# Sorting edges by type: 96 of 392 columns placed by indirect transfers to a table in memory

### Which function is being tuned?

```python
def _L0_gnn_ref(x, edge_index, edge_type, weight, bias):
    row, col = (edge_index[0], edge_index[1])
    xt = jnp.einsum('ni,rio->rno', x, weight)            # 8 weights
    messages = xt[edge_type, col]
    out = jax.ops.segment_sum(messages, row, num_segments=num_nodes)
    return jax.nn.relu(out + bias)

def _L1_gnn_ref(feat, W_self, W_neigh, src, dst):
    h_sparse = _maxk(feat @ W_neigh, 32)                 # top 32 of each row
    summed = segment_sum(h_sparse[src], dst)
    return feat @ W_self + summed / max(degree, 1)

h = relu(layernorm(x)); x = x + _L0_gnn_ref(h, stack([src, dst]), edge_type, weight, bias)
h = relu(layernorm(x)); x = x + _L1_gnn_ref(h, W_self, W_neigh, src, dst)
```

### What does the change do?

VectorE writes the pairs (src + 1, dst + 1) of the first 96 columns to `pair_of` and their places to `place_i`. GpSimd issues 96 indirect transfers, each of 128 pairs of 8 bytes, to a table `pairs` of 51,200 pairs in memory, which a transfer at the start has filled with zeros. The table is read back in one transfer after all 96, TensorE turns it with eight transposes into PSUM banks 5 and 6, and VectorE merges it with the decoded banks by a maximum. The one-hots run over the other 296 columns, 74 batches in place of 98.

```diff
+SHARE = 96
+NBC = (TILES - SHARE) // B
...
+    pairs = nc.dram_tensor("pairs", [SLOTS * P, 2], F32).ap()
...
+        place_i = sb("place_i", [P, SHARE], I32)
+        pair_of = sb("pair_of", [P, SHARE, 2])
+        QP = SLOTS // 4
+        pair_back = view(zone_a, 0, [4, P * 2])
+        blank = view(zone_c, 6 * B * D, [SLOTS, 2])
...
 # sync queue, between the loads of the edges and the fill of agg
+            sp.wait_ge(blank_set, 1)
+            sp.dma_start(pairs.rearrange("(p t) k -> p t k", p=P), blank).then_inc(pairs_blank, 16)
 # sync queue, ahead of the store of bucket_rows
+            sp.wait_ge(pairs_put, 16 * SHARE)
+            sp.dma_start(pair_back[0:QP, :, :], pairs.rearrange("(c p r) k -> p c (r k)", c=4, p=QP)
+                         ).then_inc(pairs_back, 16)
             sp.wait_ge(rawf_done, 1)
 # GpSimd
+            nc.gpsimd.memset(blank, 0.0).then_inc(blank_set, 1)
...
+            wait_alone(pool, pairs_blank, 16)
+            wait_alone(pool, pairs_ready, 1)
+            for c in range(SHARE):
+                pool.indirect_dma_start(
+                    out=pairs[:, :], out_offset=bass.IndirectOffsetOnAxis(ap=place_i[:, c:c + 1], axis=0),
+                    in_=pair_of[:, c, :], in_offset=None,
+                ).then_inc(pairs_put, 16)
 
             pool.wait_ge(agg_set, 32)
 # VectorE
             slots_of_positions()
+            v.tensor_scalar(pair_of[:, :, 0], tab["src"][:, 0:SHARE], 1.0, None, ALU.add)
+            v.tensor_scalar(pair_of[:, :, 1], tab["dst"][:, 0:SHARE], 1.0, None, ALU.add)
+            v.tensor_scalar(place_i[:, :], pos[:, 0:SHARE], -1.0, None, ALU.add).then_inc(pairs_ready, 1)
...
-            pipeline(dve, NB, (one_hots, 0))
-            dve.wait_ge(hot_used, NB)
+            pipeline(dve, NBC, (one_hots, 0))
+            dve.wait_ge(hot_used, NBC)
...
             decode(bank[1][:, s], key0[:, s], SLOTS)
+            dve.wait_ge(pairs_turned, 1)
+            link(v.scalar_tensor_tensor(key0[:, s], bank[6][:, s], -1.0, key0[:, s], ALU.add, ALU.max))
             link(v.tensor_scalar_max(from0[:, s], key0[:, s], 0.0))
...
             decode(bank[0][:, s], key0[:, s], SLOTS)
+            link(v.scalar_tensor_tensor(key0[:, s], bank[5][:, s], -1.0, key0[:, s], ALU.add, ALU.max))
 # ScalarE
-            pipeline(act, NB, (slot_hots, 0))
+            pipeline(act, NBC, (slot_hots, 0))
 # TensorE
-            pipeline(pe, NB, (collect, 0))
+            pipeline(pe, NBC, (collect, 0))
+            pe.wait_ge(pairs_back, 16)
+            for k in range(2):
+                for c in range(4):
+                    last = nc.tensor.transpose(bank[5 + k][:, c * QP:(c + 1) * QP],
+                                               pair_back[0:QP, c, :].rearrange("p (r k) -> p k r", k=2)[:, k, :],
+                                               ident[0:QP, 0:QP])
+            last.then_inc(pairs_turned, 1)
```

More of the change, by code:

```diff
@@ L375, in graph_layers @@
         weights_in = sem("weights_in")
+        blank_set = sem("blank_set")
+        pairs_blank = sem("pairs_blank")
+        pairs_ready = sem("pairs_ready")
+        pairs_put = sem("pairs_put")
+        pairs_back = sem("pairs_back")
+        pairs_turned = sem("pairs_turned")
         own = sem("own")
@@ L850, in one_hots @@
                 wait_from(dve, slot_near, b - 1, b, 2)
-                v.tensor_copy(fields4[p][:, :, :], fields[:, bass.ds(b * B, B), :]).then_inc(fields_done, 1)
+                v.tensor_copy(fields4[p][:, :, :], fields[:, bass.ds(b * B + SHARE, B), :]).then_inc(fields_done, 1)
                 def of(k):
-                    return fields16[:, k - 1, bass.ds(b * B, B)].unsqueeze(1).to_broadcast([P, P, B])
+                    return fields16[:, k - 1, bass.ds(b * B + SHARE, B)].unsqueeze(1).to_broadcast([P, P, B])
                 v.tensor_tensor(one_row[p], iota4[:, :, :], of(SLOT_ROW), ALU.is_equal).then_inc(row_hot, 1)
@@ L883, in _ @@
             decode(bank[0][:, s], key0[:, s], SLOTS)
-            link(v.tensor_scalar(tmp_f[:, s], key0[:, s], 0.0, float(N + CODE), ALU.is_lt, ALU.mult))
+            link(v.scalar_tensor_tensor(key0[:, s], bank[5][:, s], -1.0, key0[:, s], ALU.add, ALU.max))
+            link(v.tensor_scalar(tmp_f[:, s], key0[:, s], 0.0, float(N + 1), ALU.is_lt, ALU.mult))
             link(v.tensor_tensor(key0[:, s], key0[:, s], tmp_f[:, s], ALU.add))
@@ L1427, in collect @@
                     first = isinstance(b, int) and b == 0 and j == 0
-                    final = isinstance(b, int) and b == NB - 1 and j == B - 1
+                    final = isinstance(b, int) and b == NBC - 1 and j == B - 1
                     for k, rows in enumerate((one_src, one_dst)):
```

### What does the profiler show before the change?

How to read it: one execution, slowest core, us unless ns; L and a number is a source line. 1 busy time by engine, 2 the same in 40 slices (tenths; PEclk the granted TensorE clock), 3 DMA queues, 4 the chain that set the end, 5 groups by cost and what they waited for, 6 DMA issues and landing times.

```text
span 3440.8 us, 65201 instructions
## 1 busy us (share of the span) xinstructions
PE 2600.2 (76%) x10740; PEld 1671.2 (49%) x10741; DVE 2807.7 (82%) x12128; ACT 2562.7 (74%) x7632; POOL 2439.1 (71%) x1732
## 2 busy tenths in 40 slices
PE   3667877777888888887777777777777757777777
PEld 2336756656666666665333333333333334545544
DVE  7776588887888888885899999999999965566566
ACT  4775567777666666664999999999999946666665
POOL 0006787888888888886788888888888855556664
PEclk8997888989999999998999999999999978888888
DMA  9703555665555555555454545445454447777776
GB/s 365 281 0 72 96 110 122 125 126 105 95 93 93 95 92 95 92 94 95 151 191 175 192 173 186 179 180 186 171 193 172 169 162 239 247 244 244 248 249 203
DMA packets 304527, 550.54 MB, mean 160 GB/s; under 512 B 31672, under 2 KB 200010, under 8 KB 304414
## 3 DMA queue, kind: packets, MB, share of 16 engines
q1 hardware_dynamic: 208798, 392.97, 32.7%
q0 software_dynamic: 95616, 156.31, 23.5%
HBM read 290.48 MB, written 258.68 MB: 160 GB/s over the span
## 4 chain that ended last, share of the span: by engine, by line
issue 26%; DVE 24%; PE 21%; POOL 14%; ACT 6%; DMA 4%; DVEq 2%; another core or an unknown queue 2%; POOLq 1%; ACTq 0%; SPq 0%
PE banks L1615 9%; DVE best L1164 6%; DVE w L1171 6%; DVE zone_c L1171 5%; POOL rows_in L660 5%; POOL agg L672 4%; PE banks L1515 3%; DMA rows_in<-in_x,gidx 3%; PE banks L1430 2%; POOL zone_c L705 2%; DVE zone_c L1200 2%; PE banks L1456 2%; PE banks L1526 2%; PE banks L1503 1%
## 5 line engine op out<-in xcount | busy, mean ns | idle before, releaser
L1587 PE MATMUL banks<-w,hT 128*128 128x512 f32 x1568 | 763.8, 644 | 248.6 <-ACT hT L1366 248.6
L672 POOL DMA_INDIRECT agg<-msg,sidx x400 | 655.1, 1638 | 142.2 <-issue 125.0
L660 POOL DMA_INDIRECT rows_in<-in_x,gidx x400 | 423.4, 1059 | 390.8 <-DVE gidx L882 258.4
L1587 PEld LDWEIGHTS banks<-w,hT 128*128 128x128 f32 x1568 | 312.5, 204 | 642.1 <-issue 503.4
L1615 PE MATMUL banks<-w,zone_c 128*128 x1568 | 465.6, 454 | 190.4 <-ACT zone_c L1394 58.9
L1200 DVE SCALAR_TENSOR_TENSOR zone_c<-banks,rdeg,zone_c 128x256 f32 x784 | 379.4, 484 | 269.1 <-issue 105.3
L739 POOL DMA_INDIRECT w<-hs,gidx x392 | 372.4, 950 | 249.6 <-issue 106.2
L1615 PEld LDWEIGHTS banks<-w,zone_c 128*128 128x128 f32 x1568 | 324.0, 224 | 332.3 <-issue 276.2
L1515 PE MATMUL banks<-w,hT 128*128 x1600 | 452.7, 408 | 20.6 <-issue 20.0
L1164 DVE MAX8 best<-zone_c 128x8 f32<-128x256 f32 x980 | 406.2, 676 | 7.6 <-ACT zone_c L1359 7.6
L1526 PE MATMUL banks<-msg,cross 128*128 128x256 f32 x798 | 271.3, 424 | 175.6 <-issue 104.7
(11 more groups left out here) (238 smaller groups left out, 6611.3 us busy)
## 6 DMA issues: line engine op xcount, KB each, us to landing
out_rows<-zone_c SPq DMA_DIRECT2D x196, 512.0 KB, 2.7
agg<-bias SPq DMA_DIRECT2D x2, 25344.0 KB, 97.5
zone_c<-agg SPq DMA_DIRECT2D x98, 512.0 KB, 6.1
hs<-zone_c SPq DMA_DIRECT2D x98, 512.0 KB, 3.6
zone_c<-out_rows SPq DMA_DIRECT2D x98, 512.0 KB
rows_in<-in_x SPq DMA_DIRECT2D x97, 512.0 KB, 5.3
keyrow<-key_rows SPq DMA_DIRECT2D x100, 160.0 KB
zone_c<-bucket_rows SPq DMA_DIRECT2D x28, 448.0 KB
```

The source lines that it names most:

```text
L660: pool.indirect_dma_start(out=rows_in[p][:, j, :], out_offset=None, in_=x[:, :], in_offset=bass.IndirectOffsetOnAxis(ap=gidx[p][:, j:j + 1 ...
L672: pool.indirect_dma_start(out=agg[:, :], out_offset=bass.IndirectOffsetOnAxis(ap=sidx[p][:, j:j + 1], axis=0), in_=msg[p][:, j * D:(j + 1) ...
L1587: last = mm(bank[4 + j][:, :], hT[p][:, c, j * P:(j + 1) * P], w1[:, c, :], start=(c == 0), stop=(c == KC - 1))
```

### What were the times without the change?

| what | before |
|---|---|
| time, median of three runs (lowest to highest) | 3437.91 us (3435.68 to 3438.82) |
| profiled execution, its time and its span | 3442.54 us, 3440.8 us |
| busy over the span: PE / DVE / ACT / POOL | 76% / 82% / 74% / 71% |
| granted TensorE clock, mean | 0.909 |
| 60 to 100 us: DVE, ACT, PE busy of 40 us; DMA share | 31.16, 31.02, 25.76 us; 1.05 |
| 100 to 150 us: DVE, ACT, PE, POOL busy of 50 us; DMA share | 39.16, 38.61, 32.60, 0.00 us; 0.96 |
| 150 to 200 us: DVE, ACT, PE, POOL busy of 50 us; DMA share | 39.19, 38.89, 31.77, 0.00 us; 0.00 |

### What was predicted before the run?

The pair stage's chain of batches was taken to bound the start: 24 x 2.23 = 53.4 us removed, some 3 us added, net gain 50 us if the table is back in time, hence 3388 us, range 3381 to 3415.

### What happened to the run time?

The edit cost 1.6% of the run time.

The changed kernel took 3490.83 us (median; 3486.63 to 3496.17) against 3438.03 us (3434.12 to 3440.12) for the kernel before: a ratio of 1.0156 with a 95% interval from 1.0145 to 1.0167, so 53 us slower. The profiled execution has a span of 3487.4 us and a mean granted TensorE clock of 0.903 (before 0.909).

What follows compares the result with a forecast made beforehand.

Steps and rivals of the forecast that it cites:

- the other 74 batches keep their pace beside the transfers: Pair stage: assumed without a check; each batch stays at 2.23 us, so the banks are ready at about 208 us.
- the price of the transfers: GpSimd from near 41 us: 1.25 us each quiet, 1.5 us beside a busy VectorE, 120 to 144 us for 96.
- The return of the table: After the last transfer: completion and reading back, some 7 us by estimate, done before the banks at 208 us.
- the named way to end slower: Transfers over 2.4 us each, from crowded DMA engines or 8-byte writes; table past 278 us, time about 3455 us; slower 0.08.
- the fill: Fill of agg, keeping the DMA engines full until about 145 us; small pairs delay it, its end has 60 us slack.
- what the removed batches are worth: Pair stage: 24 of 98 batches at 2.23 us take 53.4 us off the chain, net gain 50 us.
- The added work: Pair stage chain: three small VectorE operations 0.6 us, two merges about 0.6 us each, unhidden transposes about 1 us; some 3 us.
- the crowded DMA engines: During the fill until about 145 us: one transfer could take over 2.4 us there, bringing the table past 278 us.
- its upper price of 1.5 us: One GpSimd transfer beside a busy VectorE: 1.20 + 0.30 us, giving 144 us for 96, over at 185 us.

### Why was the prediction wrong?

**The outcome and its cause.** The forecast was 3388 us (3381 to 3415), faster; the kernel took 3490.83 us against 3438.03, 53 us slower. While GpSimd issued its 96 indirect transfers back to back (one in 1.265 us, 42 to 164 us), the pair stage came to make one batch in some 22 us in place of one in 2.23. With the transfers alone left out the kernel took 3375.87 us (ratio 0.9849), with a pause after every eight of them 3395.94 us (0.990), and with the same number of transfers issued by the sync queue 3383.93 us (0.9843). The main cause is therefore the gapless stream of transfers issued by GpSimd, which delays TensorE's hand-over to VectorE by up to 40 us, and not the data that it moves.

**The step that failed: the other 74 batches keep their pace beside the transfers.** The prediction subtracted 24 batches of 2.23 us from the stage and asked only whether GpSimd's transfers end in time. It took for granted that the other 74 batches cost what they had cost beside an idle GpSimd. They did not: in the trace after, VectorE starts batches at 106.02 and 128.47 us. The batch at 106.02 us needed TensorE's products that had ended at 70.35 us. The trace has the change of TensorE's count at 105.85 us, while VectorE to ScalarE took 0.3 us in the same stretch and ScalarE to TensorE 0.1 us. So it is TensorE's count for the others that comes late. The ends of matmuls are modelled in a profile, so whether the products were late with it is not known, but the next batch's had begun at 86.32 us. From the fifth batch (52.5 us) to the twelfth (177.7 us) seven intervals took 125.2 us; at 2.23 us each they would have taken 15.6. The stall cost 109.6 us, the 24 batches gave back 53.4, and some 2 us were added (see below): 58.2 us later, and the first gather in fact moved from 264.95 to 323.10 us, 58.2 us.

**The warning in the trace of the kernel before.** The rows chosen for the prediction gave the right price for one transfer, but none showed what a stream does to the others, and the prediction gave that no chance. The trace of the kernel before does show it, in the second layer. There GpSimd gathers at a pitch of 1.25 us, in stretches of up to eight, and ScalarE, VectorE and GpSimd wait for a count of TensorE's. ScalarE's and GpSimd's waits from 2850 to 3200 us (us in total, times, longest):

```profile
ACT zone_c L1394 <- remote: 44.8, 12, 6.6
POOL w L739 <- remote: 21.6, 8, 3.0
```

TensorE's count changes late there as in the stall. GpSimd paused there after a gather that ended at 2852.39 + 0.95 = 2853.34 us, and then seven changes of TensorE's count are recorded within 0.33 us, from 2855.09 to 2855.42 us. A long stream alone was no sign: in the first layer 458 transfers without a pause, at a mean pitch of 1.62 us, left TensorE's recorded counts on time (0.1 us at most).

**Right: the price of the transfers.** They were put at 1.25 to 1.5 us each, over at 161 to 185 us; they had a pitch of 1.265 us and ended at 164.4 us. The return of the table, for which some 7 us were estimated, took about 5 (the last recorded change of its semaphore is at 169.7 us). The table was back long before anyone was ready for it, so the named way to end slower, transfers at over 2.4 us each beside the fill, did not happen.

**Right: what the removed batches are worth.** Net 50 us were forecast; with the transfers left out the kernel was 55.4 us faster, of which 51.4 us ahead of the first gather. The added work, put at 3 us, thus cost 53.4 - 51.4 = 2.0 us there: the first batch starts 1.06 us later (41.91 us against 40.85), the first merge takes 0.57 us, and the transposes (1.08 us) hide behind the first decode.

**Not the fill.** The prediction saw the one danger in the crowded DMA engines. With the transfers held back until the fill had landed the kernel took 3484.40 us (1.0161): full pace before 141 us with the DMA engines at 1.05, and two batches in 35 us afterwards with them at 0.02. Transfers that read the 8-byte pairs in place of writing them changed nothing either (3488.76 us).

**The pace decides.** With a fill of a scratch tile behind each transfer, a pitch of 2.3 us, no batch was held up; the kernel took 3442.91 us (ratio 1.0017) mainly because the table then kept TensorE waiting for 53 us after the last product. The first layer's mean pitch of 1.62 us, half of it adding transfers, made no recorded count over 0.1 us late. At 1.265 us the hold-up lasts until the stream ends: the last late batch starts at 177.7 us, 13 us behind the last transfer. Where above 1.265 us it begins was not measured, nor which part of issuing a transfer from GpSimd does it.

**Two rules beside the trace.** The Trainium skill, "SBUF — State Buffer", section "SBUF: two separate sides", warns of the opposite direction: VectorE can keep GpSimd from writing a transfer's descriptors, which then look slow. By that rule the transfers would have stretched. Stretched transfers do occur in the kernel before, where gathers of the first layer that meet a VectorE operation of 3.01 us:

```profile
331.11 3.01 DVE L970 TENSOR_TENSOR zone_c<-iota_w,high 128x5488 f16<-128x5488 f16 x1
331.20 3.79 POOL L660 DMA_INDIRECT rows_in<-in_x,gidx  x1 [0.30 <-ACT msg L1253]
```

A few such gathers also raise the mean there to 1.20 us, from which the prediction took its upper price of 1.5 us. Beside the pair stage's short operations the transfers kept a median of 959 ns (with a pause after every eight, one-hots running) against 962 ns in the stall, so it is not what happened here. The Trainium skill, "VectorE: DVE Perf Modes", section "The TRN2 errata", mentions a bug by which increments at a high rate from one engine can deadlock another, and advises to space them. No run here locked up, and 33 increments per us from the sync queue's transfers did no harm; but spacing GpSimd's transfers did remove the stall, so the advice helped where its stated reason was not shown.

### What carries over to other kernels?

Idle time on GpSimd is not free for a long run of indirect transfers. Before pricing them, look at a stage of the kernel that already issues them at the same pitch beside a loop that turns on TensorE's counts, and see whether the waits for those counts are named there ("PE") or have lost their releaser ("remote"). Give the interference a chance of its own where they have, or where there is no such stage. Put a wait for the landings after every few transfers, or other work between them; here a pause after eight turned 1.6% slower into 1.0% faster. When three engines fall idle together while a fourth is busy and its own instructions have not grown longer, follow one hand-over at a time in the timeline: the one that takes tens of us is the one to explain.

### What did the runs show of the hardware that was not expected?

- A stream of GpSimd's transfers at a pitch of 1.265 us delayed VectorE's release by TensorE by up to some 36 to 40 us, the batches then some 22 us apart, with the fill or without it, for writes and for reads. A pitch of 2.3 us did not, nor did the first layer's 458 transfers at a mean of 1.62 us, nor 96 transfers from the sync queue in 46.8 us. Stretches of eight gathers at 1.25 us, in the second layer of the kernel before, already delayed ScalarE by up to 6.6 us.
- A gather of GpSimd that met a VectorE operation on two tensors of 3.01 us took up to 3.79 us in place of about 1: between 300 and 420 us of the kernel before, all five such operations have a gather beside them that ends 0.87 us after they do.
- The work of TensorE itself was hardly touched: its eight products ran in 2.85 us in the stall, at a granted clock of 0.55 in that stretch, near its level of 1.2 GHz after the long idle times, against 1.53 us for eight at 1.00. That slowing is a consequence: it is 1.3 us in each 22.4.
- The scratch fills of GpSimd had a price of their own for VectorE. Its groups from 60 to 140 us, first with the fills, then with the sync queue's transfers and GpSimd idle:

```profile
L893 DVE TENSOR_SCALAR zone_c<-iota_h,fields 128x400 f16<-128x400 f16 x86 | 45.6, 577 | 0.0
```

```profile
L890 DVE TENSOR_SCALAR zone_c<-iota_h,fields 128x400 f16<-128x400 f16 x90 | 24.0, 318 | 0.0
```

The same operation took 577 ns in place of 318, while the operations on two tensors kept theirs; VectorE was then busy without a gap, and the batches fell into step with GpSimd's pitch of 2.3 us. The Trainium skill, "SBUF — State Buffer", section "Who interferes with whom", names this operation among those that can share a port pair with GpSimd, one of the two then waiting for the other's whole instruction; these two rows agree.
